# A three-layer compressed interaction network with gathers and an MLP: layer 0 of the first group in plain float32, another split of its tiles, gathers and weight loads

### Which function is being tuned?

```python
# 1024 samples, 39 tables, rows of 16; three layers of 128 maps
e = stack([tbl_f[ids[:, f]] for f in range(39)], axis=1)        # [1024, 39, 16]
x0 = xk = e
for W in (f0, f1, f2):                                           # (39*39, 128), (128*39, 128), (128*39, 128)
    z = einsum('bfd,bgd->bfgd', x0, xk).reshape(b, 39 * g, d)
    xk = einsum('bpd,pm->bmd', z, W);  outs.append(xk)
z = concatenate(outs, axis=1).sum(-1)                            # [1024, 384]
h = concatenate([z, dense_ctx], axis=1)                          # [1024, 400]
h = maximum(h @ W_top1 + b_top1, 0);  h = maximum(h @ W_top2 + b_top2, 0)
y = h @ W_top3
```

### What was edited?

For quads 0 to 4 (those whose layer 0 runs before or within the first group) layer 0 is one float32 matmul a chunk; the product is written over the rotated copy in SBUF, which the next copy may overwrite only when TensorE has read it. In the first group ScalarE has banks 1, 4 and 7 of a tile (12 features), VectorE 27, and GpSimd adds 14 sums. The gathers of the second group go 18 ahead of the first tile, none in tile 0 and 3 or 4 in each of tiles 1 to 6; those of the third group 2 a tile in tiles 10 to 15 of the first group, and the other 27 in tiles 0 to 7 of the second. The second half of the layer 1 weights, and all weights issued behind it, are loaded only when the first group's gathers have landed; the layer 2 weights at the start of the second group, since the unsplit layer 0 weights now lie in their tile. TensorE and ScalarE wait for the MLP's weights at the second group.

```diff
@@ -25,7 +25,8 @@
 BANKS = -(-F // FPB)
 RING = 4
 SLOTS = TILES * BANKS
-ACT_BANKS = ((1, 4, 6, 9), (1, 4, 6, 9))
+
+ACT_BANKS, FIRST_ACT_BANKS = (1, 4, 6, 9), (1, 4, 7)
 BLK = 8
 NBLK = P // BLK
 NARR = 8
@@ -48,18 +49,21 @@
     return range(FPB * u, min(F, FPB * u + FPB))
 
 
+def act_banks(j):
+    return ACT_BANKS if j else FIRST_ACT_BANKS
...
@@ -109,6 +114,8 @@
+THIRD_LAST, THIRD_PER_TILE = 8, 2
...
@@ -117,6 +124,16 @@
 
 def slabs_of(c):
     return min(RPC, ROT - RPC * c)
+
+
+def is_whole(n):
+
+    return n <= QUADS
+
+
+def splits_before(n, c):
+
+    return 0 if is_whole(n) else CHUNKS * (n - QUADS - 1) + c
 
 
 def build(nc, ids, dense, tables, w0, w1, w2, wt1, bt1, wt2, bt2, wt3, c_ident, c_sel, c_mask, y):
@@ -177,12 +194,15 @@
 
         w1_stage = p2[:, 0:F, :].rearrange("g f m -> g (f m)")
         z0 = parts[0:RPC * F].rearrange("p a s m -> p (a s m)")[:, 0:CHUNKS * COLS].rearrange("p (c n) -> p c n", n=COLS)
-        va, vb, vs = x2[0:RPC * F, 0:CHUNKS, :], x2[0:RPC * F, CHUNKS:2 * CHUNKS, :], x2r[0:RPC * F, 0:CHUNKS, :]
+        va, vb = x2[0:RPC * F, 0:CHUNKS, :], x2[0:RPC * F, CHUNKS:2 * CHUNKS, :]
+
+        vs = w2_sb[0:RPC * F, F - CHUNKS:F, :]
 
 
         w2_flat, parts_flat, blk_flat = (t[:].rearrange(f"g {a} {b} -> g ({a} {b})") for t, a, b in
                                          ((w2_sb, "f", "m"), (parts.rearrange("p a s m -> p a (s m)"), "a", "n"), (blk, "t", "n")))
         widths = [q * D + 1 for q in per]
+        assert sum(widths) <= (F - CHUNKS) * M
         block_of = [w2_flat[0:SMALL_ROWS, sum(widths[:i]):sum(widths[:i + 1])] for i in range(len(small))]
 
 
@@ -326,7 +346,7 @@
                 in_xt = (g - 1) * SLOTS + XP_T_SLOT[q] + XT_AFTER + 1
                 for c in range(CHUNKS):
                     product = (n - 2) * QSLOTS + (Z1_AT if n == 2 else Z_AT)[c]
-                    if j * SLOTS + s == max(in_xt, product + 1):
+                    if j * SLOTS + s == max(in_xt, product + (L0 if is_whole(n - 1) else 0) + 1):
                         yield n, c
 
         def x0_is_gathered(eng, g):
...
@@ -403,6 +423,9 @@
                     sp.dma_start(dst[F * r:F * (r + 1), 0:n, :], rows).then_inc(v_in, 16)
             sp.dma_start(ids_all[:, 1:GROUPS, :], ids[P:B, :].rearrange("(j p) f -> p j f", p=P)).then_inc(ids_in, 16)
             for k, banks in enumerate(W1_PARTS):
+                if k:
+
+                    x0_is_gathered(sp, 0)
                 fs = slice(FPB * banks[0], min(F, FPB * (banks[-1] + 1)))
                 sp.dma_start(w1_stage[:, fs.start * M:fs.stop * M],
                              w1[fs.start * M:fs.stop * M, :].rearrange("(f g) m -> g f m", g=M)).then_inc(w1_in[k], 16)
@@ -419,7 +442,7 @@
 
                 sp.wait_ge(xt_copied, n + 1)
                 if n > 1:
-                    sp.wait_ge(z_ready, CHUNKS * (n - 1) + c + 1)
+                    sp.wait_ge(l0_done if is_whole(n - 1) else z_ready, CHUNKS * (n - 1) + c + 1)
                 for k in range(slabs_of(c)):
                     r = RPC * c + k
                     sp.dma_start(x_rot[F * k:F * (k + 1), c, :], xt[r:r + F, n % 2, :]).then_inc(rot_in[c], 16)
@@ -458,10 +481,12 @@
 
             for c in range(CHUNKS):
                 rotate(1, c)
-            sp.wait_ge(block_ready, PICKS)
-            sp.dma_start(w2_sb[:], w2.rearrange("(f g) m -> g f m", g=M)).then_inc(w2_in, 16)
             for j in range(GROUPS):
                 for s in range(SLOTS):
+                    if j == 1 and s == 0:
+                        sp.wait_ge(block_ready, PICKS)
+                        sp.wait_ge(l0_done, CHUNKS * (QUADS + 1))
+                        sp.dma_start(w2_sb[:], w2.rearrange("(f g) m -> g f m", g=M)).then_inc(w2_in, 16)
                     if s == LAST_HALF_SLOT and j > 0:
                         last_half(j - 1)
                     if s == Y_SLOT and j > 1:
@@ -496,7 +521,15 @@
                 reach(pool, s0_added, (QUADS - 1) * g + q - 1)
                 pool.tensor_tensor(s0[:, g % S0_RING, :], s0[:, g % S0_RING, :], s0_quad[:], ALU.add).then_inc(s0_added, 1)
 
-            def spread(n):
+            def spread(g, n):
+
+                early = TILES - GATHER_FROM
+                if g == 1 and n > early:
+                    first = spread(1, early)
+                    return first - (first - F) * (n - early - 1) // (GATHER_LAST - 1)
+                if g == 2:
+                    first = THIRD_PER_TILE * early
+                    return THIRD_PER_TILE * n if n <= early else first - (first - F) * (n - early) // THIRD_LAST
                 return min(F, -(-F * n // GATHER_TILES))
 
 
@@ -515,16 +548,16 @@
             for q in range(1, QUADS):
                 permute_x0(pool.tensor_copy, 0, q).then_inc(xp0_ready, 1)
             pool.wait_ge(ids_in, 16)
-            gathers(1, 0, spread(TILES - GATHER_FROM))
+            gathers(1, 0, spread(1, TILES - GATHER_FROM))
             pool.wait_ge(v_prep, CHUNKS + 2)
             for j in range(GROUPS):
                 for i in range(TILES):
-                    if i < GATHER_LAST and j + 1 < GROUPS:
+                    if i < (THIRD_LAST if j == 1 else GATHER_LAST) and j + 1 < GROUPS:
                         n = i + TILES - GATHER_FROM
-                        gathers(j + 1, spread(n), spread(n + 1))
+                        gathers(j + 1, spread(j + 1, n), spread(j + 1, n + 1))
                     if i >= GATHER_FROM and j + 2 < GROUPS:
                         n = i - GATHER_FROM
-                        gathers(j + 2, spread(n), spread(n + 1))
+                        gathers(j + 2, spread(j + 2, n), spread(j + 2, n + 1))
                     if not by_vector(j, i):
                         add_up(pool, j, i)
                     if i % TQ == TQ - 1 and i < TILES - 1:
@@ -594,14 +627,13 @@
                     reach(pe, x1_lo_ready, n)
                     reach(pe, s0_reduced, n)
                 rows, k = rows_of(c), (CHUNKS * q + c) % 2
-                if n == 0:
-
-                    pe.wait_ge(z_ready, c + 1)
-                    pe.matmul(x1_ps[:], vs[0:rows, c, :], z0[0:rows, c, :],
+                if is_whole(n):
+                    pe.wait_ge(z_ready, CHUNKS * n + c + 1)
+                    pe.matmul(x1_ps[:], vs[0:rows, c, :], (x_rot if n else z0)[0:rows, c, :],
                               start=(c == 0), stop=(c == CHUNKS - 1)).then_inc(l0_done, 1)
                     return
-                pe.wait_ge(z_hi_ready, CHUNKS * (n - 1) + c + 1)
-                pe.wait_ge(z_lo_ready, CHUNKS * (n - 1) + c + 1)
+                pe.wait_ge(z_hi_ready, splits_before(n, c) + 1)
+                pe.wait_ge(z_lo_ready, splits_before(n, c) + 1)
                 terms = ((v_hi, z_hi), (v_lo, z_hi), (v_hi, z_lo))
                 for i, (v, zz) in enumerate(terms):
                     last = pe.matmul(x1_ps[:], v[0:rows, c, :], zz[0:rows, k, :],
...
@@ -711,8 +743,9 @@
             pe.wait_ge(v_lo_ready, 1)
             pe.wait_ge(w1_hi_ready, BANKS)
             pe.wait_ge(w1_lo_ready, BANKS)
-            pe.wait_ge(mlp_in, 16 * 6)
             for j in range(GROUPS):
+                if j == 1:
+                    pe.wait_ge(mlp_in, 16 * 6)
                 for s in range(SLOTS):
                     i, u = divmod(s, BANKS)
                     layer1(j, i, u)
...
@@ -762,7 +795,7 @@
                     copy_xt(next_x0(j, s, XT_AFTER))
                 if due(j, s, A_AT, 0) and due(j, s, A_AT, 0)[0] > 1:
                     stand_by(due(j, s, A_AT, 0)[0])
-                if chunk_due(j, s, HI):
+                if chunk_due(j, s, HI) and not is_whole(chunk_due(j, s, HI)[1]):
                     c, n, q, _ = chunk_due(j, s, HI)
                     rows, k = rows_of(c), (CHUNKS * q + c) % 2
                     act.wait_ge(z_ready, CHUNKS * n + c + 1)
@@ -831,17 +864,18 @@
             stand_by(1)
             x1_high(0)
             copy_xt(2)
-            act.wait_ge(mlp_in, 16 * 6)
             for j in range(GROUPS):
+                if j == 1:
+                    act.wait_ge(mlp_in, 16 * 6)
                 xp_is_ready(act, j)
                 for s in range(SLOTS):
                     i, u = divmod(s, BANKS)
-                    if u in ACT_BANKS[i % 2]:
...
@@ -865,10 +899,10 @@
         @block.vector
         def _(dve):
             def ahead(j, s):
-                if chunk_due(j, s, LO):
+                if chunk_due(j, s, LO) and not is_whole(chunk_due(j, s, LO)[1]):
                     c, n, q, _ = chunk_due(j, s, LO)
                     rows, k = rows_of(c), (CHUNKS * q + c) % 2
-                    dve.wait_ge(z_hi_ready, CHUNKS * (n - 1) + c + 1)
+                    dve.wait_ge(z_hi_ready, splits_before(n, c) + 1)
                     reach(dve, l0_done, CHUNKS * n + c - 1)
                     dve.tensor_tensor(z_lo[0:rows, k, :], z_ps[0:rows, :], z_hi[0:rows, k, :].bitcast(FP32),
                                       ALU.subtract).then_inc(z_lo_ready, 1)
@@ -878,8 +912,10 @@
```

(49 more changed lines are left out.)

### Where does the old version spend its time?

One profiled execution on the slowest core, in us unless ns is written; L12 is line 12 of the kernel. 1 busy time (PEld: TensorE's weight loads), 2 busy tenths in 40 slices (PEclk: granted clock), 3 DMA queues, 4 the chain that ended last, 5 costly groups with the idle time before them and its releaser, 6 DMA issues.

```text
span 1311.7 us, 22863 instructions
## 1 busy us (share of the span) xinstructions
PE 1262.8 (96%) x6027; PEld 1028.7 (78%) x6027; DVE 1159.3 (88%) x3661; ACT 810.9 (62%) x2491; POOL 977.0 (74%) x965
## 2 busy tenths in 40 slices
PE   3799999999999999999999999999999999999998
PEld 3566777788878888788887888878887888878886
DVE  6899999999899988999889998899989998899970
ACT  1556865675566756667556765667556675566543
POOL 6688788878788687877888788886878865565640
PEclk7899999999999999999999999999999999999999
DMA  7451232113221231213222132211312123120201
GB/s 206 128 134 36 63 76 66 51 28 87 55 61 38 50 85 41 57 30 80 60 52 56 25 84 61 59 47 33 89 43 61 37 59 78 39 56 22 36 0 17
DMA packets 105218, 78.28 MB, mean 60 GB/s; under 512 B 52358, under 2 KB 77904, under 8 KB 104980
## 3 DMA queue, kind: packets, MB, share of 16 engines
q1 hardware_dynamic: 94122, 73.52, 22.2%
q0 software_dynamic: 9408, 2.43, 2.0%
q10 hardware_dynamic: 1560, 0.90, 0.2%
HBM read 16.24 MB, written 4.94 MB: 16 GB/s over the span
## 4 chain that ended last, share of the span: by engine, by line
PE 84%; POOL 7%; DVE 4%; issue 3%; ACT 1%; DMA 1%; POOLq 0%; DVEq 0%; ACTq 0%
PE u_ps L632 58%; PE x_ps L607 10%; PE post_ps L661 5%; PE post_ps L652 5%; POOL xg L491 4%; POOL parts L374 3%; DVE parts L1007 2%; PE post_ps L671 2%; PE post_ps L679 1%; PE post_ps L549 1%; DVE z_lo L873 1%; DVE z_ps L882 1%; ACT parts L844 1%; DMA xg<-tbl,ids_all 1%; PE u_ps L652 1%
## 5 line engine op out<-in xcount | busy, mean ns | idle before, releaser
L1007 DVE SCALAR_TENSOR_TENSOR parts<-u_ps,xp,parts 128x128 f32<-128x128 f32 x2816 | 780.6, 342 | 75.4 <-PE u_ps L632 68.5
L844 ACT ACTIVATE parts<-u_ps,xp 128x128 f32<-128x128 f32 x1920 | 551.9, 372 | 368.7 <-PE u_ps L632 363.8
L374 POOL TENSOR_TENSOR parts<-parts 128x1024 f32<-128x1024 f32 x508 | 621.1, 1223 | 195.6 <-ACT parts L844 107.4
L632 PE MATMUL u_ps<-w_hi,x_hi 128*128 128x512 f32 (+1 forms) x1280 | 556.9, 435 | 7.3 <-DVE parts L1007 5.4
L632 PE MATMUL u_ps<-w_hi,x_lo 128*128 128x512 f32 (+1 forms) x1280 | 496.5, 388 | 0.0
L632 PE MATMUL u_ps<-w_lo,x_hi 128*128 128x512 f32 (+1 forms) x1280 | 495.3, 387 | 0.0
L491 POOL DMA_INDIRECT xg<-tbl,ids_all x294 | 283.5, 964 | 83.8 <-issue 61.8
L632 PEld LDWEIGHTS u_ps<-w_hi,x_hi 128*128 128x128 f32 x1280 | 241.5, 189 | 69.7 <-DVE parts L1007 26.0
L632 PEld LDWEIGHTS u_ps<-w_hi,x_lo 128*128 128x128 f32 x1280 | 240.2, 188 | 49.6
L632 PEld LDWEIGHTS u_ps<-w_lo,x_hi 128*128 128x128 f32 x1280 | 242.1, 189 | 39.1
L770 ACT ACTIVATE z_hi<-z_ps 117x512 fp32r<-117x512 f32 (+1 forms) x217 | 130.9, 603 | 63.8 <-DVE z_ps L882 59.5
(11 more groups left out here) (105 smaller groups left out, 624.9 us busy)
## 6 DMA issues: line engine op xcount, KB each, us to landing
x_rot<-xt SPq DMA_DIRECT2D x620, 78.0 KB
x2r<-x SPq DMA_DIRECT2D x256, 32.0 KB
xg<-tbl,ids_all POOLq DMA_INDIRECT x294
x_rows<-xp SPq DMA_DIRECT2D x8, 320.0 KB, 4.8
blk<-x_rows SPq DMA_DIRECT2D x128, 20.0 KB
wt_sb<-W_top SPq DMA_DIRECT2D x1, 768.0 KB, 10.1
w_cols<-L_rec_f SPq DMA_DIRECT2D x1, 760.5 KB
w_rows<-L_rec_f SPq DMA_DIRECT2D x1, 760.5 KB
```

What stands on the lines that cost most here:

```text
L374: eng.tensor_tensor(s[:, to:to + count], s[:, to:to + count], s[:, of:of + count], ALU.add).then_inc(add_step, 1)
L632: last = pe.matmul(out, x1[:, q % 2, r * P:(r + 1) * P], w[:, cols], start=(k == 0), stop=(k == 2))
L844: act.activation(parts[:, i % 2, features_of(True, i, u) + k, :], u_ps[s % RING][:, k * M:(k + 1) * M], ACT.Copy, scale=xp[:, j % 2, i, f: ...
L1007: dve.scalar_tensor_tensor(acc, prod, x0, acc, ALU.mult, ALU.add).then_inc(dve_part, 1)
```

### How fast was the old version?

| what | before |
|---|---|
| median of 3 runs (lowest to highest) | 1313.21 us (1312.55 to 1313.78) |
| the profiled execution's own time | 1313.74 us |
| span of the profile | 1311.7 us |
| TensorE matmul busy | 1262.8 us (96%) |
| VectorE busy | 1159.3 us (88%) |
| GpSimd busy | 977.0 us (74%) |
| ScalarE busy | 810.9 us (62%) |
| layer 1 of the first group, 480 matmuls | 52.4 us to about 192 us |
| layer 1 of the second group, 480 matmuls | about 192 us to about 340 us |

### What happened to the run time?

The kernel needs nearly the same time, 0.34% less.

| | before | after |
|---|---|---|
| median | 1313.21 us (1312.55 to 1316.59) | 1309.27 us (1308.47 to 1310.39) |
| span of the profile | 1311.7 us | 1307.4 us |
| ScalarE, VectorE, GpSimd busy | 810.9, 1159.3, 977.0 us | 783.5, 1154.5, 966.8 us |

The ratio is 0.9966, with a 95% interval of 0.9954 to 0.9977: about 4 us faster, and clear of the noise.

A forecast was written before the change was run, and what follows sets the result against it. TensorE, VectorE and GpSimd limit the first group in turn, TensorE alone the later ones. Minus 4 us in the first group, 1 us gained ahead of the loop, plus 0.5 in the second: minus 4.5, 1308.7 us, range 1303.5 to 1313.0.

The forecast's parts named there:

- GpSimd is late, and that is the loss of the first group.: First group: GpSimd issues 18 gathers before its first sum, VectorE waits 8.0 us; 480 layer 1 matmuls take 140 us, need 130.
- Most of the 10 us of stalls should go: First group: GpSimd adds 13 blocks a tile instead of 16, with no gathers ahead of the first sums and 6 fewer overall.
- TensorE becomes the limit at 136 us: First group: 28 unsplit layer 0 chunks cost TensorE 6 us more, making it the limit at about 136 us.
- net minus 4 us for the group: First group: fewer GpSimd stalls against TensorE's dearer unsplit chunks, together minus 4 us.
- the 6 us forecast: First group, TensorE: an unsplit chunk takes 0.9 us against 0.67 for three split matmuls; 28 chunks cost 6 us more.
- The earlier gathers give 1 us ahead of the loop.: Ahead of the loop: gathers land about 4 us sooner, but ScalarE still has weights to round; 1 us gained.
- 40 to 41 forecast: Ahead of the loop: the second half of the weights, sent for later, should land at about 40 to 41 us.
- The second group costs 0.5 us.: Second group: 6 more gathers in its first half, plus 0.5 us.
- the gathers of the third group come too late: Part of the strongest opposite case: last gathers miss ScalarE's copies; 1317 us in all; slower by over 0.2% at 0.08.

### Why was the prediction right in its total, and in which steps not?

The prediction was 1308.7 us, minus 4.5 us; it took 1309.27 us, a ratio of 0.9966 (0.9954 to 0.9977), about minus 4 us.

**The main cause.** GpSimd's sums became shorter, and VectorE got room for the work that makes them so. In the first seven tiles GpSimd has no pause: gathers and sums follow each other, and a tile can start only when the tile before the last is added up. With 14 partial sums instead of 17 a tile's sum takes 4.8 us instead of 5.7, which is some 6 us in seven tiles (an estimate from these two times); the seventh tile is added up at 124.0 instead of 131.0 us, the eighth at 130.1 instead of 136.8. With four banks on ScalarE in the first group again, and so 17 sums, and all else as changed, the eighth was added up at 135.4 us, and the kernel took 1311.19 us (ratio to the kernel before 0.9980, 0.9971 to 0.9989): about half of the gain is gone.

The unsplit layer 0 is what makes the shorter sums possible: with it split again and three banks kept, VectorE waited for nothing at all from 66 to 200 us, and the kernel took 1319.42 us (ratio 1.0042, 1.0026 to 1.0058), slower than before the change. It is probably also in the half that stays with 17 sums: from 130 to 200 us VectorE was busy 64.5 us there and 69.4 us in the kernel before. How that half divides between the unsplit layer 0, the spread of the gathers and the later weight loads was not measured.

**"GpSimd is late, and that is the loss of the first group."** Right for the first seven tiles; in the second half of the group VectorE, busy 69.4 of the 70 us from 130 to 200, was as tight. But the prediction put the cure down to the gathers as much as to the sums, and there it was wrong. It counted 18 gathers ahead of the first sum before and none after; the traces have 21 and 18. With the old spread of the gathers and all else as changed, the first sum came 3.5 us later and the seventh at 123.9 us as against 124.0, since 39 gathers stand ahead of it either way; the kernel took 1309.60 us (ratio 0.9972, 0.9962 to 0.9983), which overlaps with the changed kernel's. For an engine without a pause it counted little here in which order its work stands, and much how much of it stands ahead of the point where others wait.

**"Most of the 10 us of stalls should go; TensorE becomes the limit at 136 us; net minus 4 us for the group."** The direction was right, the terms weren't. From 66 to 230 us VectorE's wait for GpSimd fell from 8.0 to 2.2 us, but 6.8 us of waits for TensorE came up. The group lasted 145.7 us before, not 140: matmuls across the borders of the windows of 10 us had been counted twice. After, it lasts 142.9 us, minus 2.7 us. The first eight tiles end 6.7 us sooner; the last eight take 63.0 instead of 61.3 us. There TensorE carries the chain of waits after, between the stretches of VectorE's reductions:

```profile
159.24 1.10 PE x_ps L632 x2
160.34 4.11 PE u_ps L664 x18
164.44 0.86 PE x_ps L632 x2
165.31 3.98 PE u_ps L664 x18
```

The third row gives the cost of an unsplit chunk (x_ps, two passes), 0.86 us, where three split matmuls 0.23 us apart take 0.69: 28 chunks cost 4.8 us of TensorE, not the 6 us forecast.

**"The earlier gathers give 1 us ahead of the loop."** Mis-sized, and little of it is kept. The first gathers did land 4 us sooner, and ScalarE took up the second half of the weights at 39.86 us (40 to 41 forecast, 40.24 before). In the changed kernel's profile layer 1 starts 2.3 us sooner, far more than these 0.4 us: the rounding of the weights, on which the forecast of 1 us rested, had not set the start. But GpSimd began the second group's gathers no sooner, at 40.59 against 40.78 us. With the loads put back (the second half of the layer 1 weights sent for at once, as before), layer 1 started at 53.0 instead of 50.2 us, and the first group ended at 193.6 instead of 193.1 us; the time was 1310.56 us, its ratio to the kernel before 0.9973 (0.9962 to 0.9983). What the loads are worth hangs on when GpSimd's gathers begin: put alone into the kernel before, where they began 2.0 us sooner, they took it from 1313.46 to 1311.88 us (ratio 0.9982, 0.9971 to 0.9992), though layer 1 started 1.1 us later. In the changed kernel they are worth about 1 us by the ratios, and as the intervals overlap it can be nothing; this stays open.

**"The second group costs 0.5 us."** About right in size, but the reason given is not what the trace shows: of the 5.0 us gained at the end of the first group 4.2 are left at the first matmul of this group's layer 2, which runs within the second. In the changed kernel's profile TensorE stood idle for 1.6 us from 193.1 us; its granted clock was then 0.66 from 195 to 200 us, and six matmuls of layer 1 came 0.43 us apart instead of 0.23, at the lower of its two levels, 1.2 GHz: some 1.2 us. With the loads put back there was the same pause of 1.6 us, but the clock stayed at 1.00, and the same matmul came at 221.2 instead of 222.2 us. What the 6 gathers that were moved into the second group cost was not measured by itself. That the gathers of the third group come too late, which the prediction named, does not show.

The total was right partly by luck, because two errors offset each other: in the profile the start came 1.3 us sooner than forecast, and the group lasted 1.3 us longer. The two hang together, as GpSimd's chain holds the first tiles to its own times whenever layer 1 starts.

### What carries over to other kernels?

Find the engine that has no pause in a stretch, and count the work that stands in its queue ahead of each point where others wait for it; in this kernel moving work within that queue gave nothing clear of the noise, and of a start of TensorE's layer 1 that came 2.8 us sooner 0.5 us was left at the end of the group. A partial sum taken off a chain of adds can be worth more than the vector instructions that it moves to another engine, as long as that engine is given room first: here three features moved to VectorE gained about 2 us with layer 0 unsplit, while with it split again the kernel was 6 us slower than before. And take the length of a stage from its first and last instruction: counts in windows count what lies across a border twice.

### What did the runs show of the hardware that was not expected?

GpSimd's three copies of x0 (SBUF to SBUF) took 2.99 us before, where the gathers came so late that VectorE had already ended its subtractions of weights. In the changed kernel they run beside the five subtractions w_lo, both of whose inputs lie in SBUF, and take 6.74 us, of which the first alone takes 4.71, while the subtractions keep their 3.09 us. With the later weight loads alone put into the kernel before, it was the other way round: the copies took 3.75 us and the five subtractions 5.42. The Trainium skill, in "SBUF — State Buffer", section "Who interferes with whom", says: "A DVE instruction with two SBUF inputs contends with a GpSimd instruction that reads SBUF". The trace agrees: one of the two sides pays some 2.3 to 3.8 us, and which one it is differs from one run to another. In the changed kernel's profile that is how gathers that landed 4 us sooner left GpSimd only 0.2 us ahead. It is not the only way: with the old spread of the gathers the copies took 3.03 us, but the gather behind them took 4.43 us instead of 0.97, for a reason that is not shown.

TensorE's lower clock after the first group was seen in the changed kernel's profile alone, after a wait of 1.6 us. The runs with the weight loads put back, with the old spread of the gathers and with layer 0 split again have the same wait and a granted clock of 1.00 throughout that stretch, so the wait by itself does not explain it. What set it off was not tried.
